# Weights pass of a two-layer graph network: the four one-hots of a group by one two-operand VectorE instruction

**Trace summary.** How to read it: one execution, slowest core, us unless ns; L and a number is a source line. 1 busy time by engine, 2 the same in 40 slices (tenths; PEclk the granted TensorE clock), 3 DMA queues, 4 the chain that set the end, 5 groups by cost and what they waited for, 6 DMA issues and landing times. The chain is left out here.

```text
span 9011.6 us, 195307 instructions
## 1 busy us (share of the span) xinstructions
PE 5163.0 (57%) x44832; PEld 4253.5 (47%) x44833; DVE 5371.6 (60%) x19059; ACT 3622.7 (40%) x11244; POOL 6356.9 (71%) x7295
## 2 busy tenths in 40 slices
PE   0222222222688888888855545454544888766666
PEld 0111111111577777777744444444443666566665
DVE  6666666665777777777763222222222777777777
ACT  3000000000577777777732222222222555455554
POOL 1777777777377777777735777777777666677776
PEclk9999999999999999999975555555555888888888
DMA  4222222222333333333331222222222333366665
GB/s 152 57 56 56 56 56 56 57 56 53 115 108 79 78 78 78 78 79 79 78 36 61 79 79 80 80 79 79 79 79 81 72 72 71 73 158 158 155 157 152
DMA packets 904037, 762.90 MB, mean 85 GB/s; under 512 B 352949, under 2 KB 810868, under 8 KB 903989
## 3 DMA queue, kind: packets, MB, share of 16 engines
q1 hardware_dynamic: 692698, 392.17, 17.6%
q0 software_dynamic: 188224, 341.43, 13.1%
q10 hardware_dynamic: 23066, 28.74, 0.9%
HBM read 479.93 MB, written 281.95 MB: 85 GB/s over the span
## 5 line engine op out<-in xcount | busy, mean ns | idle before, releaser
L1021 POOL DMA_INDIRECT layer_bt<-table_b,layer_row x1708 | 1687.5, 988 | 651.2 <-issue 505.9
L1353 POOL DMA_INDIRECT rows_by_target<-send_msg,send_want x1708 | 1639.8, 960 | 667.5 <-issue 519.4
L591 POOL DMA_INDIRECT rows_by_source<-sort_edge,sort_row_i x1612 | 1563.9, 970 | 682.0 <-issue 485.6
L1417 PE MATMUL send_ps_x<-lut_x,send_hot_t 128*128 x5124 | 896.4, 364 | 1064.6 <-ACT send_msg L1378 1054.1
L1417 PEld LDWEIGHTS send_ps_x<-lut_x,send_hot_t 128*128 128x128 bf16 x5124 | 685.5, 139 | 1229.9 <-issue 1176.3
L1397 DVE COPY send_msg<-send_ps_x 128x384 f32<-128x384 f32 x427 | 238.0, 557 | 1580.6 <-DMA rows_by_target<-send_msg,send_want 1580.6
L552 PE MATMUL sort_pre<-sort_hot,earlier_b 128*128 128x392 bf16 x403 | 204.2, 507 | 1536.9 <-DVE sort_hot L490 1536.9
L1773 POOL TENSOR_SCALAR target_hot<-iota,target_dest 128x128 f32<-128x128 f32 x1353 | 842.4, 638 | 313.8 <-ACT target_dest L1786 301.7
L1199 PE MATMUL layer_ps_ag<-lut,layer_hot_t 128*128 x5124 | 866.9, 276 | 21.6 <-issue 6.6
L572 ACT ACTIVATE sort_edge<-sort_lo 128x12 f32 (+1 forms) x403 | 87.5, 217 | 1920.2 <-DMA sort_edge<-edge_attr 1874.4
L1873 PE MATMUL target_ps_sum<-target_msg_w,target_hot 128*128 128x128 f32 x3608 | 628.8, 327 | 354.3 <-ACT target_msg_w L1794 353.2
(11 more groups left out here) (236 smaller groups left out, 13029.3 us busy)
## 6 DMA issues: line engine op xcount, KB each, us to landing
target_msg<-rows_by_target SPq DMA_DIRECT2D x451, 256.0 KB, 3.1
weights_row<-rows_by_target SPq DMA_DIRECT2D x451, 136.0 KB, 2.6
layer_row<-rows_by_source SPq DMA_DIRECT2D x427, 140.0 KB
target_line<-sources_by_target SPq DMA_DIRECT2D x451, 128.0 KB, 3.1
sort_edge<-edge_attr SPq DMA_DIRECT2D x402, 140.0 KB, 2.4
layer_bt<-table_b,layer_row POOLq DMA_INDIRECT x1708
rows_by_target<-send_msg,send_want POOLq DMA_INDIRECT x1708, 2.4
rows_by_source<-sort_edge,sort_row_i POOLq DMA_INDIRECT x1612, 2.4
```

What stands on the lines that cost most here:

```text
L591: nc.gpsimd.indirect_dma_start(c.rows_s[:, :], bass.IndirectOffsetOnAxis(row_i[:, q, 0, j:j + 1], 0), edge[:, q, j, :], None).then_inc(edg ...
L1021: nc.gpsimd.indirect_dma_start(bt[:, q, j, :], None, c.tab_b[0:pl.n, :], bass.IndirectOffsetOnAxis(row_i[:, q, j, DST:DST + 1], 0)).then_i ...
L1353: nc.gpsimd.indirect_dma_start(c.rows_d[:, :], bass.IndirectOffsetOnAxis(want[:, q, j:j + 1], 0), msg[:, q, j, :], None).then_inc(sent[q], 16)
L1417: last = t_.matmul(ps_x[t][:, j, 0:W], hot_t[:, t, j * P:(j + 1) * P], c.lut_x[:, bass.ds(blocks[j // UNIT[0]] * (3 * W) + k * W, W)], sta ...
```

**Starting point.**

| what | us |
| --- | --- |
| median of 3 runs (lowest to highest) | 9009.4 (9005.42 to 9018.58) |
| the profiled execution | 9013.55 |
| its span in the profile | 9011.6 |
| DVE busy over the whole span | 5371.6 (60%) |
| POOL busy over the whole span | 6356.9 (71%) |
| POOL's one-hots of the weights pass (902 instructions) | 579.0 |
| DVE's one-hots of the weights pass (902 instructions) | 211.8 |

**Reference program.**

```python
edge_feat = jnp.concatenate([x[row], x[col]], axis=-1)
h = jax.nn.gelu(edge_feat @ mlp_w1 + mlp_b1, approximate=False)     # hidden width 64
edge_weight = jax.nn.sigmoid(h @ mlp_w2 + mlp_b2)[:, 0]
...
deg = jax.ops.segment_sum(ew_f, col_f, num_segments=n)              # ew_f: the weights and a one per node
dinv = jnp.where(deg > 0, jax.lax.rsqrt(deg), 0.0)
norm = dinv[row_f] * ew_f * dinv[col_f]
```

**Patch.** The compares of POOL and DVE, with their semaphores give way to one DVE instruction per group. It compares a broadcast of the bf16 row 0 to 127 with the four target numbers of the group, each broadcast over 128 elements, and writes the same 128x4x128 bf16 tile. The numbers come from the bf16 array `tmeta` that ACT filled before too, now six groups ahead in place of three. POOL keeps only the bias of the node table, which it can now do at the start of the pass.

```diff
             @block.gpsimd
             def _(pool):
                 g_ = nc.gpsimd
-                def body(at):
-                    q = at.slot(ROWS)
-                    pool.wait_ge(row_in[q], at.uses(ROWS) * 16)
-                    wait(pool, degrees_ready, at.uses(BATCH, 0, -4))
-                    pool.sem_inc(pool_step, 1)
-                    for j in range(LOW):
-                        last = g_.tensor_scalar(hot[:, at.slot(UNROLL), j, :], c.iota[:, :], row[:, q, j, T_DST:T_DST + 1], None, ALU.is_equal)
-                    last.then_inc(low_ready, 1)
-
-                run_steps(pool, groups, 0, 0, body, UNROLL)
                 g_.tensor_tensor(c.xn[:, :, :], c.xn[:, :, :], c.bias_c[:, :].unsqueeze(1).to_broadcast([P, nb, d]),
                                  ALU.add).then_inc(bias_ready, 1)
...
             def _(act):
-                    if at.has(3):
-                        act.wait_ge(row_in[at.slot(ROWS, 3)], at.uses(ROWS, 3) * 16)
-                        a.activation(c.tmeta[:, at.tiles(3), :], row[:, at.slot(ROWS, 3), :, 0:3], ACT.Copy).then_inc(fields_ready, 1)
+                    if at.has(6):
+                        act.wait_ge(row_in[at.slot(ROWS, 6)], at.uses(ROWS, 6) * 16)
+                        a.activation(c.tmeta[:, at.tiles(6), :], row[:, at.slot(ROWS, 6), :, 0:3], ACT.Copy).then_inc(fields_ready, 1)
...
             def _(dve):
-                def high_hots(at, ahead):
-                    q = at.slot(ROWS, ahead)
-                    dve.wait_ge(row_in[q], at.uses(ROWS, ahead) * 16)
+                def hots(at, ahead):
+                    dve.wait_ge(fields_ready, at.g(ahead + 1))
                     wait(dve, degrees_ready, at.uses(BATCH, ahead, -4))
-                    for j in range(LOW, G):
-                        last = v.tensor_scalar(hot[:, at.slot(UNROLL, ahead), j, :], c.iota_b[:, :], row[:, q, j, T_DST:T_DST + 1],
-                                               None, ALU.is_equal)
-                    last.then_inc(high_ready, 1)
+                    v.tensor_tensor(hot[:, at.slot(UNROLL, ahead), :, :], c.iota_b[:, :].unsqueeze(1).to_broadcast([P, G, P]),
+                                    c.tmeta[:, at.tiles(ahead), T_DST].unsqueeze(2).to_broadcast([P, G, P]),
+                                    ALU.is_equal).then_inc(hot_ready, 1)
...
                 def turn_group(at, ahead):
-                    pe.wait_ge(low_ready, at.g(ahead + 1))
-                    pe.wait_ge(high_ready, at.g(ahead + 1))
+                    pe.wait_ge(hot_ready, at.g(ahead + 1))
```

More of the change, by code:

```diff
@@ L1457, in weights_pass @@
     assert UNIT[1] == G
-    UNROLL, BATCH, ROWS, LOW = 16, 4, 8, 2
+    UNROLL, BATCH, ROWS = 16, 4, 8
     TAIL = (groups - 1) // BATCH * BATCH + 2 * BATCH - groups
@@ L1473, in weights_pass @@
         row_in = [s.sem(f"row_in{q}") for q in range(ROWS)]
[L1475 to L1478, removed]
+        (half_ready, hot_ready, fields_ready, turned, hot_t_ready, p_ready, gelu_ready, prod_ready, logit_ready,
+         tanh_ready, part_ready, split_ready, degrees_ready, added, bias_ready) = s.sems(
+            "half_ready hot_ready fields_ready turned hot_t_ready p_ready gelu_ready prod_ready logit_ready "
+            "tanh_ready part_ready split_ready degrees_ready added bias_ready")
         def size(at):
@@ L1490, in body @@
                     q = at.slot(ROWS)
-                    wait(sp, low_ready, at.g(1 - ROWS))
-                    wait(sp, high_ready, at.g(1 - ROWS))
                     wait(sp, fields_ready, at.g(1 - ROWS))
@@ L1547, in _ @@
                 act.wait_ge(half_ready, 1)
-                run_steps(act, groups, 3, TAIL, body, UNROLL)
+                run_steps(act, groups, 6, TAIL, body, UNROLL)
             @block.vector
@@ L1601, in body @@
                     if at.has(4):
-                        high_hots(at, 4)
+                        hots(at, 4)
                     if at.has(0):
```

**Forecast.** The prediction took DVE to set the pace in the weights pass. From 9009 us it added 97 us for DVE's longer compare and took off 6 and 3 us given back, about 9097 us, with a range of 9060 to 9130 us.

**Outcome.** The edit cost 1.6% of the run time.

The changed kernel took 9160.4 us (median of 4, 9141.6 to 9164.1) against 9013.0 us before, run beside it (median of 4, 9005.4 to 9018.6): a ratio of 1.016, 95% interval 1.0142 to 1.0178. It is 147 us slower. The forecast had the direction, but not the size: 9160 us lies above its range.

A forecast was written before the change was run, and what follows sets the result against it.

The forecast's parts named there:

- DVE sets the pace: Weights pass: DVE is the limit, its one-hots waiting only 17.8 us over 451 groups; PE and POOL have room.
- 73% was forecast: Weights pass: PE's busy share would fall from 81% to some 73%, and PE may lose some clock.
- The new compare takes 685 ns: DVE, weights pass: one two-source compare of 512 elements, estimated at 685 ns from rows of 196 and 392 elements.
- The way to a faster kernel: DVE's compare, all bf16, might run at the one-source rate, 381 ns; time near 8965 us; chance of faster 0.10.
- What it replaces takes 0.470 us a group, so the loss is 97 us: DVE, weights pass: the removed pair of compares costs 0.470 us a group; the new compare adds 0.215 us, 97 us in all.
- Given back, 6 us: DVE's product with w2: without POOL's reads it may fall from 429 ns towards 416 ns, about 6 us in all.
- POOL's bias sum at the start instead of the end is worth a few us: Weights pass: POOL's bias sum moves off its end, worth a few microseconds at most, 3 us in the sum.

**Why the prediction was right in direction and wrong in size.**

**The main cause of the loss.** In the weights pass DVE was already the engine that sets the pace, and the change gave it POOL's two one-hots a group. From the start of the one-hots to the start of DVE's next instruction a group took 0.345 us before and 0.604 us after; 0.259 us in 451 groups is 117 us of the 128 us by which the pass grew (894.2 to 1022.6 us). The form of the instruction is not the cause: with POOL out of the pass and four one-operand compares on DVE, the pass took 1003.6 us, and with POOL keeping its two and DVE using the two-operand form for the other two, 902.1 us, close to before. The forecast, 97 us of loss less 9 us given back, failed in the price of the pair that was removed, and in a term that it left out, the moving address of the target numbers; what was given back was too small as well.

**DVE sets the pace: right.** Before, it stood idle for 17.8 us ahead of its one-hots in the whole pass, 3.9 us of that for loaded rows; PE, ACT and POOL had room, and the time that POOL was freed of was worth little. After, POOL is idle in the pass and DVE as busy as before, 157 of 200 us. In that stretch PE's busy share fell from 81% to 77% (73% was forecast) and its granted clock from 0.89 to 0.84, as thought possible, and DVE still didn't wait for it.

**The new compare takes 685 ns: right as its length.** It was estimated from the 196- and 392-element rows and came out at 683 ns (median). The way to a faster kernel, the higher rate of the one-operand compare because all operands are bf16, did not occur: with the target numbers read in f32 instead, the compare took 682 ns. The Trainium skill, "VectorE: DVE Perf Modes", section "What auto-detection actually checks", says that the doubled mode for a 16-bit two-source instruction needs a step of plus or minus one in every tensor. Here the second operand stands still for 128 elements, and the trace agrees with 683 ns for 512 elements.

**What it replaces takes 0.470 us a group, so the loss is 97 us: too small.** Both sides of that difference were busy times. The pair's 0.470 us held one compare of 11.6 us that had been blocked (last section), 0.026 us a group, and it counted the pair's end, which the next instruction overlaps. By starts, the pair cost 0.345 us, 0.125 us less. The compare's 0.685 us counted its end too; by starts it cost 0.604 us, 0.081 us less. The pair's fault is the larger by 0.044 us a group, the 20 us by which the term was short: it is 117 us, not 97.

**A step that was missing: the address of the numbers, 31 us, and the wait for them, 5 us.** The new compare reads `tmeta` at an address that moves with the loop, so DVE's queue has one more instruction, of 86 ns, to work off ahead of each compare. Behind a reduction of 0.42 us this is hidden: the compare starts 0.34 us after the reduction's start in both kernels. Behind the short splitting steps and degree sums it isn't: there it starts 0.20 us and 0.12 us later than the pair did. With the numbers read from the loaded rows, at fixed addresses, the pass fell from 1022.6 to 986.1 us; with ACT's count waited for again, but the address still fixed, it took 991.6 us. That the queue was the limit, and not ACT, is shown by these two runs and by its records: the instruction of 86 ns is there only where the address moves, and with it the compare starts 0.304 us after the start of the last splitting step, without it 0.167 us. The same read in bf16 from a fixed address wasn't tried; the compare is as long with either type.

**Given back, 6 us: too small.** Without POOL the product with w2 fell from 429 to 418 ns, as forecast, and its successor starts 0.011 us sooner (with fixed addresses), 5 us in all; but the five short splitting steps also ran faster, 0.841 instead of 0.954 us from first to last, once in four groups, 13 us in 113 batches. With 2 us at their end that is 20 us. The sum 117 + 36 - 128 leaves 25. About 2 us of the rest are the move of POOL's bias sum, and about 3 us were never lost: counted from start to start over the whole pass the compare's term is 114 us, since the few compares ahead of the first product don't each add 0.259 us.

**POOL's bias sum at the start instead of the end is worth a few us: right in size, by luck.** It runs for 13.4 us in either place and holds one DVE compare for about 11 us in either place, which was not foreseen. At the end some 11 us fell away; at the start the first product came 18.4 us into the pass instead of 8.7 us.

The forecast of +88 us would have needed the address to be free: with fixed addresses the pass was 91.9 us longer than before. It came near that by luck, with two errors against each other, 20 us too little for the compare and 16 us too little given back. The rest of the 147 us lies outside the pass, 10 us of the profiled difference ahead of it, mostly in layer 0's gathers, whose code is unchanged, and 5 us behind it. Whether that belongs to the change stays open; in the experiments the same gathers took 2251 to 2260 us, against 2222 us before, with code unchanged, so such shifts come without one.

**What to carry to other kernels.**

Before work moves between engines, find the one that never waits in that stage. What DVE was given here it paid for in every group, in either form of the compare (the pass grew by 92 us and 109 us with fixed addresses), and the idle POOL gave back only some 20 us. Price an instruction by the time from its start to the next one's start on the same queue, and look at the longest of a group before using its mean. An operand at an address that moves with the loop costs an extra queue instruction: free behind a reduction of 0.42 us, some 0.14 us behind short ones here (0.304 against 0.167 us).

**What the hardware showed that was not expected.**

One POOL instruction blocked a DVE compare until it ended. In the changed kernel POOL's bias sum starts 3.0 us ahead of the first compare; POOL's and DVE's timeline:

```profile
6958.81 13.38 POOL L1502 TENSOR_TENSOR xn<-xn,bias_c 128x6272 f32<-128x6272 f32 x1 [5.66 <-POOLq L1342]
...
6961.85 13.29 DVE L1547 TENSOR_TENSOR weights_hot<-iota_b,tmeta 128x512 bf16<-128x512 bf16 x5 [2.70 <-ACT tmeta L1513]
```

The five compares took 13.29 us together, and one of them 10.9 us, the longest of its group; PE's first transpose starts only at 6972.8 us, 0.6 us behind POOL's end. In the kernel before, the same sum stood at the end and a pair of compares took 11.78 us there:

```profile
7814.89 13.40 POOL L1514 TENSOR_TENSOR xn<-xn,bias_c 128x6272 f32<-128x6272 f32 x1
...
7816.74 11.78 DVE L1561 TENSOR_SCALAR weights_hot<-iota_b,weights_row 128x128 bf16<-128x128 bf16 x2
```

The Trainium skill, "SBUF — State Buffer", section "SBUF: two separate sides", says that DVE and GpSimd share one pair of ports as a lock, which whichever starts first holds for its whole instruction, against DVE instructions in a two-port mode or, where the GpSimd instruction reads SBUF, with two inputs in SBUF. Both blocked compares agree with that: each ended within 0.6 us of the end of POOL's sum, and the reduction and the four degree sums that DVE ran meanwhile at the end of the pass were as short as elsewhere (0.42 us, and 1.06 us for the four).

The small, spread part goes with POOL too: the short splitting steps between POOL's compares ran 0.954 us from first to last, and 0.841 us without POOL. That it is the same lock is not shown: POOL's compares took 0.60 us each (median), but the longest product with w2 took 0.52 us, against 0.43 us without POOL, so no hold for a whole POOL instruction is seen there.
